# Reordering the first layer's opening: context turned and keys projected first, the masks' rows as full rows

**Trace summary.** The page is one execution under the profiler, slowest core; times in us unless marked ns, Lnnn a source line. Parts: engine busy times, 40 slices in busy tenths (PEclk is TensorE's granted clock), DMA queues, the critical chain, the costliest instruction groups (busy, mean ns, idle before and its releaser), DMA issues. The chain is left out here.

```text
span 97.7 us, 2388 instructions; the slowest of 8 cores (96.8 to 97.7 us)
## 1 busy us (share of the span) xinstructions
PE 88.9 (91%) x928; PEld 78.7 (80%) x928; DVE 63.4 (65%) x176; ACT 57.2 (59%) x133; POOL 45.0 (46%) x71
## 2 busy tenths in 40 slices
PE   5999999999999869899999998989999999999920
PEld 5997988888877657788878885869999999998910
DVE  5732447999448965439987424432899788798570
ACT  3225355987124929257899471217985998886000
POOL 4799899994000242059999991050000033200520
PEclk9999999999999999999999999999999999999995
DMA  1989999995000000000000000000000000000001
GB/s 39 216 243 299 291 326 330 336 352 215 13 3 7 3 0 0 0 0 0 0 7 0 7 0 0 0 0 0 7 0 0 0 0 0 7 3 0 0 0 54
DMA packets 2671, 6.74 MB, mean 69 GB/s; under 512 B 719, under 2 KB 1616, under 8 KB 2276
## 3 DMA queue, kind: packets, MB, share of 16 engines
q1 hardware_dynamic: 2308, 6.32, 21.0%
q10 hardware_dynamic: 288, 0.19, 0.9%
q0 software_dynamic: 64, 0.08, 0.4%
HBM read 6.46 MB, written 0.13 MB: 67 GB/s over the span
## 5 line engine op out<-in xcount | busy, mean ns | idle before, releaser
L272 PE MATMUL BK<-zeros 128*128 128x256 f32 x104 | 20.0, 329 | 2.5 <-DVE zeros L1002 1.2
L866 DVE TENSOR_REDUCE mxs<-BK 128x2 fp32r<-128x512 f32 (+1 forms) x28 | 17.6, 685 | 5.2 <-PE BK L332 2.9
L272 PEld LDWEIGHTS BK<-zeros 128*128 128x128 f32 x104 | 16.1, 220 | 3.5 <-DVE zeros L1002 1.2
L709 ACT ACTIVATE P<-BK 128x512 f32<-128x512 f32 (+1 forms) x28 | 14.3, 580 | 3.6 <-PE BK L378 3.6
L730 ACT ACTIVATE P<-BK,late 128x256 f32<-128x256 f32 x32 | 12.6, 481 | 1.6 <-PE BK L466 1.6
L989 DVE TENSOR_TENSOR stacks_sb<-P,stacks_sb 128x512 fp32r<-128x512 f32 x16 | 10.9, 692 | 1.6 <-ACT stacks_sb L736 1.0
L1115 POOL TENSOR_TENSOR w1l<-w1raw,w1h 128x1024 fp32r<-128x1024 f32 x4 | 9.4, 2376 | 3.4 <-DVE lo_q L852 3.4
L482 PE MATMUL BK<-stacks_sb,w2h 128*128 128x256 f32 x32 | 9.5, 298 | 0.1
L357 PE MATMUL BK<-stacks_sb 32*128 32x128 f32 (+1 forms) x112 | 9.5, 282 | 0.1
L1115 POOL TENSOR_TENSOR w2l<-w2raw,w2h 128x1024 fp32r<-128x1024 f32 x4 | 9.4, 2386 | 0.0
L462 PE MATMUL BK<-hi_k,w1h 128*128 128x256 f32 x32 | 9.1, 285 | 0.1
(11 more groups left out here) (221 smaller groups left out, 204.3 us busy)
## 6 DMA issues: line engine op xcount, KB each, us to landing
w1raw<-in_w SPq DMA_DIRECT2D x2, 1024.0 KB, 10.7
w2raw<-in_w SPq DMA_DIRECT2D x1, 2048.0 KB, 17.7
late<-in_late SPq DMA_DIRECT2D x1, 472.0 KB, 5.8
wkv<-in_kv SPq DMA_DIRECT2D x1, 320.0 KB, 8.8
wqo<-in_qo SPq DMA_DIRECT2D x1, 320.0 KB, 9.3
wkv<-in_kv SPq DMA_DIRECT2D x1, 256.0 KB, 4.5
wqo<-in_qo SPq DMA_DIRECT2D x1, 256.0 KB, 5.0
cin<-in_ctx ACTq DMA_DIRECT2D x1, 128.0 KB, 3.1
```

What stands on the lines that cost most here:

```text
L272: pe.matmul(dst, zeros[:, 0:128], zeros[:], start=start, stop=True, skip_group_check=True)
L709: act.activation(P[:, at:at + len(ts) * w], bank(kbank(2 * n + j), 0, len(ts) * w), ACT.Exp, scale=SCALE).then_inc(s["exp_sb"], 1)
L866: dve.tensor_reduce(mxs[l][:, q, at:at + len(ts)], BK[:, QBANKS[l][n][j]].rearrange("p (h k) -> p h k", k=keys), AX, ALU.max).then_inc(s[" ...
```

**Starting point.**

| what | value |
|---|---|
| time, median of 3 runs | 99.65 us (99.6 to 99.66) |
| profiled execution: its own time | 99.52 us |
| profiled execution: span | 97.7 us on the slowest core (cores 96.8 to 97.7) |
| busy: TensorE matmuls, VectorE, ScalarE, GpSimd | 91%, 65%, 59%, 46% of the span |
| granted TensorE clock from 0 to 30 us of the span | 1.00 |
| context (`cin`): issued, to landing | 0.74 us, 3.1 us |
| `x` (`xin`): issued, to landing | 0.74 us, 2.9 us |
| key weights (`wkv`, first 256 KB): issued, to landing | 1.18 us, 4.5 us |
| query weights (`wqo`, first 256 KB): issued, to landing | 1.65 us, 5.0 us |
| mask rows (`rows`): issued, to landing | 1.24 us, 4.8 us |
| `late`, first half of `w1`: issued, to landing | 3.53 us and 5.23 us, 5.8 us and 10.7 us |
| `rstd_lnx` on GpSimd, needed by the normalised `x` | starts 4.76 us, 0.72 us |
| normalised `x` on VectorE | two from 5.52 us, 0.61 us together |
| copy of the turned `x` (`xnT`) on ScalarE | starts 7.00 us, 0.38 us |
| `hi_k`, `hi_q` on ScalarE | start 8.49 and 9.09 us, 0.48 us each |
| first split of `w1` on ScalarE | starts 17.91 us |

**Task.**

```python
x = x + tanh(g_xattn[0]) * L0_xattn(_layernorm(x), ctx_1024, Wq, bq, Wk, bk, Wv, bv, Wo, bo, 64, 192)
# inside L0_xattn, 16 heads of 8 features
qh = (q @ Wq + bq).reshape(B, N, H, d).transpose(0, 2, 1, 3)
kh = (kv @ Wk + bk).reshape(B, N, H, d).transpose(0, 2, 1, 3)
scores = einsum('bhqd,bhkd->bhqk', qh, kh) * scale
mask = trinity_mask(64, 192)   # 3 image chunks attend to themselves; text to all images and causally to text
attn = softmax(where(mask, scores, -inf))
```

**Patch.** The tile `rows` gets 128 partitions. VectorE fills it with zeros ahead of its other fills; GpSimd issues the load of its first 4 partitions after that, and behind the identity matrix instead of ahead of it. TensorE's program has 15 instead of 22 matmuls of zeros ahead of the context, 5 instead of 4 behind it, and none between the projections. The turning of `x` comes behind the key projection, then the keys' mask rows, the query projection, the queries' mask rows. Each spreading waits for its own part (`hi_k`, `lo_k`, `hi_q`, `lo_q`) instead of for the `lo` ahead of both. ScalarE copies the turned `x` behind the key weights and the bias columns. `main_k` stays in `WARM` but is used no more.

```diff
-WARM = {'load': 22, 'ctx': 4, 'main_k': 2, ...
+WARM = {'load': 15, 'ctx': 5, 'main_k': 2, ...
...
-        rows = sb("rows", [NSEG, NROWS], F32R)
+        rows = sb("rows", [128, NROWS], F32R)
...
             turn(TURNED, lambda qt: cin[:, qt]).then_inc(s["ctxT_ps"], 1)
-            turn_normed("lnx", bank(6))
-            keep_warm("ctx", bank(5))
+            keep_warm("ctx", bank(0))
             pe.wait_ge(s["pick_sb"], 1)
...
             pe.wait_ge(s["ctxT_sb"], 1)
             project("k", 0, KMAIN[0], ctxT)
-            pe.wait_ge(s["normedT_sb"], 1)
-            pe.wait_ge(s["bnat_sb"], 1)
-            keep_warm("main_k", bank(5))
-            project("q", 0, TURNED, xnT[0])
+            turn_normed("lnx", bank(6))
+
             pe.wait_ge(s["rows_in"], 16)
             stack_rows("k", 0, range(NT))
+            pe.wait_ge(s["normedT_sb"], 1)
+            project("q", 0, TURNED, xnT[0])
             stack_rows("q", 0, range(NT))
             pe.wait_ge(s["spread_set"], 6)
+            pe.wait_ge(s["hi_k"], 1)
+            spread_high("k", range(NT))
             pe.wait_ge(s["lo_k"], 1)
-            spread_high("k", range(NT))
             spread_low("k", 0, range(NT))
+            pe.wait_ge(s["hi_q"], 1)
+            spread_high("q", (0, 1))
             pe.wait_ge(s["lo_q"], 1)
-            for ts in ((0, 1), (2, 3)):
-                spread_high("q", ts)
-                spread_low("q", 0, ts)
+            spread_low("q", 0, (0, 1))
+            spread_high("q", (2, 3))
+            spread_low("q", 0, (2, 3))
...
             copy(ctxT[:], TURNED, "ctxT_ps", 1, "ctxT_sb")
-            copy(xnT[0][:], bank(6), "normedT_ps", 1, "normedT_sb")
             natural("k", 0, "k0_in")
             copy(bnat[:], bank(5, 0, 4), "bnat_ps", 1, "bnat_sb")
+            copy(xnT[0][:], bank(6), "normedT_ps", 1, "normedT_sb")
...
             dve.memset(zeros[:].bitcast(F32), 0.0).then_inc(s["zeros_set"], 1)
+            dve.memset(rows[:].bitcast(F32), 0.0).then_inc(s["rows_blank"], 1)
...
-            pool.dma_start(rows[:], rows_in).then_inc(s["rows_in"], 16)
             pool.memset(eye[:], 0.0).then_inc(s["eye_blank"], 1)
...
+            pool.wait_ge(s["rows_blank"], 1)
+            pool.dma_start(rows[0:NSEG], rows_in).then_inc(s["rows_in"], 16)
             pool.memset(halfs[:], -0.5).then_inc(s["halfs_set"], 1)
```

More of the change, by code:

```diff
@@ L29 @@
 NSEG = 4
-WARM = {'load': 22, 'ctx': 4, 'main_k': 2, 'columns': 3, 'max': 4, 'divide': 3, 'on': 2, 'x1': 3, 'stats': 7, 'stats1': 3, 'root': 4, 'fp6': 3,
+WARM = {'load': 15, 'ctx': 5, 'main_k': 2, 'columns': 3, 'max': 4, 'divide': 3, 'on': 2, 'x1': 3, 'stats': 7, 'stats1': 3, 'root': 4, 'fp6': 3,
         'xd': 3, 'x2': 4, 'turned': 3, 'main_q': 7, 'last': 8}
```

**Estimate beforehand.** The opening was taken as bound by TensorE's own program up to the first scores at 12.97 us. Scores 1.0 to 1.2 us earlier gave 99.65 less about 1.0, 98.65 us, range 98.2 to 99.3.

**After the run.** Change in run time: +1.0%.

The changed kernel took 100.65 us (median of five executions, 100.4 to 102.42) beside 99.66 us (99.6 to 101.52) for the kernel before: ratio 1.0104, 95% interval 1.0069 to 1.0138. It is slower, by about 1.0 us or 1.0%. One execution of each kernel (101.52 us before, 102.42 us changed) was recorded in a slower state of the chip and is left out of the ratio. The profiled execution took 100.64 us.

A forecast was written before the change was run, and what follows sets the result against it.

The forecast's parts named there:

- Seven matmuls of zeros less are 1.5 us gained: TensorE's opening: dropping seven matmuls of zeros at 0.22 us each turns the context near 4.6 us, 1.5 us earlier.
- the danger: Opening: turn to fast matmuls delayed past the spreading, some 30 losing 0.08 us each, 101.0 us; slower given 0.09.
- The key projection is then held by its weights, and nothing else waits: Opening: key weights land near 5.7 us, are copied by about 6.2; key projection near 6.4; nothing fixed behind the spreading.
- The fill of 768 columns takes about 0.8 us and delays `x` by as much: VectorE's added zeros take about 0.8 us; statistics of x move from 3.67 to about 4.4 us.
- Full rows cost what short ones do: Mask rows on TensorE: 0.14 us each, full or short, as the matmul streams 256 columns either way.
- Most of the shift reaches the end: From first scores to kernel end: scores begin 1.0 to 1.2 us earlier, and about 1.0 us comes off the time.

**Why the prediction was wrong.**

**The main cause.** The change shortened TensorE's run of zeros from 22 to 15 matmuls, and that run was what had TensorE fast, and kept it fast, by the time of the useful work. In the changed kernel the 15 zeros took 3.57 us on seven of eight cores, slow to the last; in the kernel before, the 22 took 4.24 to 5.06 us, and on six cores they had turned fast before their end. After the short run three cores did the mask rows and part of what follows slowly. Core 0 needed 5.78 us from the first mask row to the first scores where core 2 needed 4.21 us. Cores 0 and 1 had been fast for a while and fell back to a granted clock of 0.50 (1.2 GHz): core 0 from 8.5 us to 11.2 us, right behind a wait of 1.39 us for the mask rows, core 1 from about 8.9 us to 12 us, some 1.4 us after a wait of 1.49 us for the constants. Core 6 was slow from the start until about 10 us. With only the zeros put back (22 ahead of the context, 4 instead of 5 behind it), the changed kernel took 99.12 us, ratio 0.9959 (0.9945 to 0.9974), against 1.0104 (1.0069 to 1.0138) without: 1.4 to 1.5 us are the zeros'. With the short run kept and eleven more zeros put into the waits behind it, it took 99.62 us, so the long run is one way to keep TensorE fast and not the only one. With the 15 zeros alone in the kernel before, it took 103.85 us. All that was run:

| new order | full rows | zeros ahead | time, us | ratio to before |
|---|---|---|---|---|
| no | no | 22 | 99.6 to 99.7 | 1 |
| no | yes | 22 | 99.42 | 0.9965 (0.9946 to 0.9983) |
| yes | no | 22 | 99.59 | 0.9985 (0.9969 to 1.0002) |
| yes | yes | 22 | 99.12 | 0.9959 (0.9945 to 0.9974) |
| no | no | 15 | 103.85 | 1.0395 (1.032 to 1.047) |
| yes | no | 15 | 101.53 (four executions, 99.03 to 103.76) | 1.0171 (1.0086 to 1.0255) |
| yes | yes | 15 | 100.65 | 1.0104 (1.0069 to 1.0138) |
| yes | yes | 15, and 11 more in the waits | 99.62 | 0.9986 (0.9964 to 1.0007) |

The Trainium skill, page "TensorE: Matmul & The Clock Gate", section "What's actually happening", says: "the default state is throttled, and activity releases the throttle". The trace agrees by the durations: the first fifteen matmuls of zeros took 3.57 us on core 0, 0.24 us each, and the five behind the context 0.94 us, 0.19 us each.

**Seven matmuls of zeros less are 1.5 us gained: the step that failed.** The context was indeed turned 1.5 us earlier (4.56 instead of 6.05 us on core 1). But the zeros were priced as waste. The slow spacing of matmuls until about 6.5 us and the fast one behind it stood in the trace of before; the prediction named the danger, that the shorter run and new waits for `x` could move the turn to fast behind the spreading, with 101.0 us, and gave slower a chance of 0.09. That is what happened on core 6 only in part (it turned fast near 10 us, in the mask rows), and with no wait for `x`. Cores 0 and 1 went another way that was not foreseen: they turned fast in time and fell back, after waits for the mask rows and the constants. So the danger was the right one, its course was not, and that the time (100.65 us) came near 101.0 is in part luck. The size of the danger was taken too low: in the kernel before with the short run alone, core 3 lost 3.2 us between the mask rows and the scores (7.21 instead of 3.99 us), where 2.4 us was forecast. And the slowest core counts: one slow core in eight is enough.

**The key projection is then held by its weights, and nothing else waits: wrong as well.** The landings of one core in one execution were taken as fixed. The constants took 4.7 us on core 1 before and 6.1 us after, and TensorE stood 1.49 us for them. The key weights landed there near 7.1 us, not 5.7 us, and the key projection began at 7.62 us instead of 6.4 us. Of the mask rows' load, moved from 1.2 to 2.2 us, the forecast counted nothing; it took 6.2 us instead of 4.5 on core 0 and held TensorE for 1.39 us. On cores with the clock up these waits cost most of what was gained: core 7 waited 1.04 us and began its scores 0.2 us earlier, where 1.0 to 1.2 was forecast. They are not the main cause: with more zeros in the same waits, and the rows as late, the kernel took 99.62 us.

**The fill of 768 columns takes about 0.8 us and delays `x` by as much: right, and a little less.** It took 0.70 us, and the statistics moved from 3.67 to 4.30 us (4.4 was forecast).

**Full rows cost what short ones do: wrong to the good.** While they stream they cost the same (eight in 1.3 us and in 1.22 us). But ahead of 4-row weights the weight loads had stood 0.3 us, and with full rows they did not; the rows part alone (full rows, their fill and their later load in the kernel before) took 99.42 us, 0.3 us less than before. The Trainium skill, page "TensorEngine Tiling (Array Packing)", section "Key Properties", says that a change of tiling mode drains the engine; the trace agrees in so far as the wait, 0.3 us on every core, stands where 4-row weights follow 128-row ones and is gone with full rows. No run shows that the wait is such a drain. With the order new and 22 zeros kept, full rows gave 99.12 us and short ones 99.59 us.

**Most of the shift reaches the end: right, with the other sign.** Cores 0, 1 and 6 lost 1.69, 1.43 and 1.07 us at the first scores and 1.5, 1.1 and 1.2 us in the span.

**What stays open.** Why one core falls and the next does not: core 5 waited 0.69 and 1.30 us and kept its clock, core 0 waited 1.39 us once and lost it. How much is owed to the fewer zeros as such and how much to the waits that TensorE then met earlier is not separated, since both the long run and zeros in the waits mend it. The short run with full rows in the old order was not run.

**What to carry to other kernels.**

Matmuls of zeros ahead of the first data may be worth their time, not waste: before taking some away, look at how long the same form of matmul takes before and behind them on every core, and keep them until the useful work runs at the short duration. Judge an opening by the worst of all cores, since landings of one load differed by over a microsecond between cores and executions. Where several parts are changed at once, put back the one that looks free: here it decided the sign.

**What the runs showed of the hardware.**

- The granted clock in the records can miss a slow stretch. In the kernel with the short run alone, core 3 shows 1.00 from 12 to 14 us and did 10 matmuls there, where core 1 did 20; in the kernel before, the zeros from 1.19 us on took 415 ns each at a recorded 1.00; on core 6 of the changed kernel matmuls of 256 columns took 415 ns (282 on core 2) at a recorded 1.00. The duration of one form of matmul is the surer witness. The Trainium skill, page "TensorE: Matmul & The Clock Gate", section "Seeing it yourself", warns that these events have been seen to be unreliable; the trace agrees, by the 415 ns at 1.00.
- The slow stretch can last long under steady work: on that core 3 matmuls ran slowly from the first at 1.19 us until about 17.5 us, with TensorE idle for only 0.67 us in between, for `x`.
- With a short run of zeros and 4-row matmuls, executions of one kernel lay between 99.03 and 103.76 us; with 22 zeros, all ten of the same order and rows lay within 99.37 and 99.77.
- The fast spacing can be gone behind a single wait: on core 0 of the changed kernel the key projection's weight loads took 188 ns each before the wait of 1.39 us, and those of the mask rows behind it 332 ns, at a granted clock of 0.50.
- Going from 128-row to 4-row weights cost the weight loads 0.3 us; padding the rows with zeros cost one 0.70 us fill on VectorE and took the wait away.
